# Routing batches of 4, 3 and 3 tiles, weight transposes in the jobs block, and last weights in four loads

## The diff under test

The second batch takes tiles 4 to 6 and the third tiles 7 to 9; the second is chosen inside the loop at tile 8 and counted at tile 9. The normalized rows XH have memory of their own that is freed before `jobs`. The transposes of the combination weights and their copies move from the end of `blend` to the start of `jobs`. `w2` is loaded in four pieces of four experts, at jobs 2, 8, 14 and 20, and ScalarE's loop over the jobs is unrolled.

```diff
-BATCHES = ((0, 4), (4, 8), (8, 10))
+BATCHES = ((0, 4), (4, 7), (7, 10))
...
@@ blend, tensor
                 rest(t)
                 if t == 6:
                     counts(0)
+                if t == NT - 1:
+                    counts(1)
                 turn(t - 1)
             logits(NT - 2)
             turn(NT - 1)
-            counts(1)
             logits(NT - 1)
             counts(2)
-            pe.wait_ge(S["bw_ok"], 1)
-            for t in range(NT):
-                ins = pe.transpose(PS[:, 5 + t // 4, (t % 4) * TN:(t % 4 + 1) * TN], bw[:, t, :, :].rearrange("p j i -> p (j i)"), P["ident"][0:TN, 0:TN])
-            ins.then_inc(S["rT"], 1)
@@ blend, vector
                     place(0)
                 if t == 7:
                     owners(0)
-            choose(1)
+                if t == 8:
+                    choose(1)
+            place(1)
             taken(NT - 2)
-            place(1)
             taken(NT - 1)
             choose(2)
             place(2)
...
-            dve.wait_ge(S["rT"], 1)
-            dve.wait_ge(S["lg_mm"], NT)
-            for q, n in enumerate((500, 500, 250)):
-                dve.tensor_copy(xs[:, 500 * q:500 * q + n], PS[:, 5 + q, 0:n]).then_inc(S["rT_ok"], 1)
@@ jobs
-        onej, jm, rc, rT, ym = P["onej"], P["jm"], P["rc"], P["rT"][0:TN, :], P["ym"][:, 0, :]
+        onej, jm, rc, rT, ym = P["onej"], P["jm"], P["rc"], P["rT"][0:TN, :], spare[0:TN, 2 * D:3 * D]
+        bw = P["bw"].rearrange("p (t j i) -> p t j i", t=NT, j=4)
@@ jobs, tensor
                 pe.sem_inc(S["s_ok"], 1)
+                for t in range(NT):
+                    ins = pe.transpose(PS[:, 5 + t // 4, (t % 4) * TN:(t % 4 + 1) * TN], bw[:, t, :, :].rearrange("p j i -> p (j i)"), P["ident"][0:TN, 0:TN])
+                ins.then_inc(S["rT"], 1)
                 pe.wait_ge(w1_in, 32)
...
-                pe.wait_ge(S["w2_in"], 16)
+                pe.wait_ge(S["w2_in"], 64)
...
+                pe.wait_ge(S["rT_ok"], 3)
                 pe.wait_ge(S["y_ok"], 1)
@@ jobs, vector
+                dve.wait_ge(S["rT"], 1)
+                for q, n in enumerate((500, 500, 250)):
+                    dve.tensor_copy(rT[:, 500 * q:500 * q + n], PS[0:TN, 5 + q, 0:n]).then_inc(S["rT_ok"], 1)
                 with dve.Fori(0, JOBS // JU) as i:
@@ jobs, scalar
-                act.wait_ge(S["xT"], JU + 2)
-                act.dma_start(w2[:, :, :, :], w2t).then_inc(S["w2_in"], 16)
-                with act.Fori(0, JOBS // JU) as i:
-                    for r in range(JU):
-                        act.wait_ge(S["h_mm"], i * JU + (r + 1))
-                        act.wait_ge(S["sum_mm"], i * JU + (r + 2))
-                        act.activation(hh[:, r % 2, :], PS[:, 2 + r % 2, 0:H1], ACT.Silu).then_inc(S["s_ok"], 1)
+                for j in range(JOBS):
+                    if j % JU == 2 and j < 4 * JU:
+                        at = slice(4 * (j // JU), 4 * (j // JU) + 4)
+                        act.dma_start(w2[:, at, :, :], w2t[:, at, :, :]).then_inc(S["w2_in"], 16)
+                    act.wait_ge(S["h_mm"], j + 1)
+                    act.wait_ge(S["sum_mm"], j + 2)
+                    act.activation(hh[:, j % 2, :], PS[:, 2 + j % 2, 0:H1], ACT.Silu).then_inc(S["s_ok"], 1)
```

More of the change, by code:

```diff
@@ L1205, with blend @@
 CONV = """a_ok agg_mm u_ok h_ok turned hT_ok p_mm hi_ok lo_ok sel_mm hx_ok o_mm b_ok x_ok dve var_ok std_ok nm_ok xh_ok xT_ok xs_ok lg_mm
-    lg_ok made oh_ok cum_mm to_ok sub_ok exp_ok bw_ok rT rT_ok"""
-def blend(nc, P, st, A, Ac, X, PS, hs2, hx, rx, dis, wide, gate, gate_in, w1_loads, w1_in, xb):
+    lg_ok made oh_ok cum_mm to_ok sub_ok exp_ok bw_ok"""
+def blend(nc, P, st, A, Ac, X, PS, hs2, hx, rx, dis, wide, rows, gate, gate_in, w1_loads, w1_in, xb):
     S, sel = st.S, P["sel"]
     S["sent"] = st.kept_sem("sent")
-    XH, xs, gw = wide("XH1", [TN, NT, D]), wide("xs1", [128, NT * TN]), wide("gw", [128, KC, NX])
+    xs, gw = wide("xs1", [128, NT * TN]), wide("gw", [128, KC, NX])
     lg, l2, cand, rev = wide("lg1", [TN, NT, NX]), wide("l2", [TN, 4, NX]), wide("cand", [TN, 2, 4, NX]), wide("rev", [TN, 4, NX])
@@ L1221, in blend @@
     onej, jm, rc = wide("onej", [128, JOBS, NX]), wide("jm", [1, JOBS], I32), wide("rc", [128, NX])
+    XH = rows.enter_context(nc.sbuf_tensor("XH1", [TN, NT, D], F32, side="right"))
     bw = P["bw"].rearrange("p (t j i) -> p t j i", t=NT, j=4)
-    P.update(rT=xs, onej=onej, jm=jm, rc=rc, ym=XH)
+    P.update(rT=xs, onej=onej, jm=jm, rc=rc)
     C0, C1, BF, AF, NW, IN, BB, AA, AB, ZZ, GG = range(11)
@@ L1470, in _ @@
             dve.tensor_tensor(bw[:, :, :, 0:4], oh[:, 0, :, :].rearrange("p t (j i) -> p t j i", j=4), oh[:, 1, :, :].rearrange("p t (j i) -> p t j i", j=4), ALU.add).then_inc(S["bw_ok"], 1)
-            dve.wait_ge(S["rT"], 1)
-            dve.wait_ge(S["lg_mm"], NT)
-            for q, n in enumerate((500, 500, 250)):
-                dve.tensor_copy(xs[:, 500 * q:500 * q + n], PS[:, 5 + q, 0:n]).then_inc(S["rT_ok"], 1)
 def jobs(nc, P, X, PS, w1, w1_in, spare, w2t, xb, out):
-    with Stage(nc, P, "mix", "dve2 z_ok w2_in xT xT_ok h_mm s_ok sum_mm mean_ok y_mm y_ok o_mm x_ok out_ok") as st:
+    with Stage(nc, P, "mix", "dve2 z_ok w2_in xT xT_ok h_mm s_ok sum_mm mean_ok y_mm y_ok rT rT_ok o_mm x_ok out_ok") as st:
         S = st.S
         xin = [st.sem(f"xin{r}") for r in range(JU)]
-        onej, jm, rc, rT, ym = P["onej"], P["jm"], P["rc"], P["rT"][0:TN, :], P["ym"][:, 0, :]
+        onej, jm, rc, rT, ym = P["onej"], P["jm"], P["rc"], P["rT"][0:TN, :], spare[0:TN, 2 * D:3 * D]
+        bw = P["bw"].rearrange("p (t j i) -> p t j i", t=NT, j=4)
         xbs, xbT = spare[:, 0:JU * D].rearrange("p (r d) -> p r d", r=JU), spare[:, JU * D:JU * D + 2 * D].rearrange("p (r d) -> p r d", r=2)
@@ L1615, in program @@
         A = A0[0:TN, :, :]
-        right = ExitStack()
-        with sb("asum", [128, NT * 128]) as asum, sb("dis", [TN, NT]) as dis, sb("rx", [NS, N], F32R) as rx, sb("sel", [TN, NT, NS], F32R) as sel, \
+        asum = ctx.enter_context(sb("asum", [128, NT * 128]))
+        right, rows = ExitStack(), ExitStack()
+        with sb("dis", [TN, NT]) as dis, sb("rx", [NS, N], F32R) as rx, sb("sel", [TN, NT, NS], F32R) as sel, \
                 sb("zt", [128, D]) as zt:
@@ L1648, in program @@
                     w1a, w1b = wide("w1a", [128, NX, 2, H1]), flat[:, 0:NX * 2 * H1].rearrange("p (e c n) -> p e c n", e=NX, c=2)
-                    blend(nc, P, st, A, Ac, X, PS, hs2, hx, rx, dis, wide, gate, gate_in, ((w1a[:, :, :, :], w1[:, 0]), (w1b, w1[:, 1])), w1_in, xb1)
+                    blend(nc, P, st, A, Ac, X, PS, hs2, hx, rx, dis, wide, rows, gate, gate_in, ((w1a[:, :, :, :], w1[:, 0]), (w1b, w1[:, 1])), w1_in, xb1)
         for tag in ("sw", "p1"):
             P["held"][tag].close()
+        rows.close()
         jobs(nc, P, X, PS, (w1a, w1b), w1_in, flat[:, NX * 2 * H1:], w2, xb1, out)
```

## The computation

```python
gate_logits = x @ gate_weight.T
top_vals, top_idx = jax.lax.top_k(gate_logits, TOP_K)          # TOP_K = 2
routing_w = jax.nn.softmax(top_vals, axis=-1)
mask = jnp.any(top_idx[:, :, None] == jnp.arange(E)[None, None, :], axis=1)
h = jax.nn.silu(jnp.einsum('td,efd->tef', x, w1))
counts = jnp.sum(mask, axis=0)
h_sum = jnp.einsum('tef,te->ef', h, mask.astype(h.dtype))
h_mean = h_sum / jnp.maximum(counts, 1)[:, None].astype(h.dtype)
y_mean = jnp.einsum('ef,edf->ed', h_mean, w2)
out = jnp.einsum('tk,tkd->td', routing_w, y_mean[top_idx])
```

## Baseline

| what | value |
|---|---|
| median of three runs | 1158.79 us |
| the profiled execution, its own time | 1157.78 us |
| its span in the profile | 1156.0 us |
| mean granted TensorE clock | 0.794 of full speed |
| PE, DVE, ACT, POOL busy | 70%, 50%, 19%, 41% of the span |
| jobs block, steady chain: L1514, L1520, L1507 of one job | 1.73 + 0.35 + 0.48 or 0.49, a step of 2.57 us |
| load of one job's rows (A<-xb, 256 KB), issue to landing | 2.7 us, median |
| scatter batches in blend: first issues on POOL | 956.7 us (tiles 0 to 3), 983.92 us (tiles 4 to 9) |
| copies of the transposed combination weights (L1474) | three, 1.59 us in all, the last ends at 1004.63 us |
| first instruction of the jobs block on DVE (L1557) | 1010.37 us |
| start of the last VectorE addition (L1580) | 1140.36 us |

### Profiler output for the unedited kernel

How to read it: one execution, slowest core, us unless ns; L and a number is a source line. 1 busy time by engine, 2 the same in 40 slices (tenths; PEclk the granted TensorE clock), 3 DMA queues, 4 the chain that set the end, 5 groups by cost and what they waited for, 6 DMA issues and landing times. The chain is left out here.

```text
span 1156.0 us, 13142 instructions
## 1 busy us (share of the span) xinstructions
PE 807.9 (70%) x3451; PEld 572.6 (50%) x3452; DVE 579.0 (50%) x1326; ACT 224.2 (19%) x475; POOL 473.6 (41%) x429
## 2 busy tenths in 40 slices
PE   3534466514786787876778797198999897169994
PEld 2423356502554554554665343145665676159971
DVE  7864444406888787882855232542333255512222
ACT  3341222101113222223321000012111232012210
POOL 1777777767777777774503100303000003400000
PEclk9765555556989898997556899598999998579997
DMA  9222223325655555523602594504400306493302
GB/s 227 79 102 102 104 106 109 109 100 158 162 140 140 136 138 134 137 65 125 281 1 67 150 362 130 172 8 176 152 1 1 147 1 217 107 396 104 100 18 89
DMA packets 75343, 145.98 MB, mean 126 GB/s; under 512 B 17717, under 2 KB 43175, under 8 KB 72493
## 3 DMA queue, kind: packets, MB, share of 16 engines
q1 hardware_dynamic: 47289, 81.93, 22.2%
q0 software_dynamic: 22656, 44.21, 12.6%
q10 hardware_dynamic: 5316, 18.96, 4.7%
HBM read 94.97 MB, written 50.04 MB: 125 GB/s over the span
## 5 line engine op out<-in xcount | busy, mean ns | idle before, releaser
L184 POOL DMA_INDIRECT work<-hv_dram,we x176 | 206.2, 1172 | 62.1 <-issue 53.4
L178 POOL DMA_INDIRECT rec_dram<-we,posI x168 | 171.7, 1022 | 78.0 <-issue 42.4
L501 PE MATMUL PS<-we 128*125 128x500 bf16 x528 | 135.6, 368 | 70.4 <-DVE we L423 41.6
L505 PE MATMUL PS<-we 128*125 128x257 f32 x352 | 115.9, 413 | 25.6 <-DVE we L436 24.9
L501 PEld LDWEIGHTS PS<-we 128*125 128x125 bf16 x528 | 77.2, 149 | 112.8 <-DVE we L423 46.7
L470 PE MATMUL PS<-work 128*128 128x128 f32 x336 | 74.5, 403 | 60.0 <-DVE work L318 51.2
L470 PEld LDWEIGHTS PS<-work 128*128 128x128 f32 x336 | 69.5, 307 | 70.4 <-DVE work L318 58.1
L423 DVE TENSOR_SCALAR we<-iota_h,we 128x1250 bf16<-128x1250 f16 x176 | 94.1, 596 | 0.0
L505 PEld LDWEIGHTS PS<-we 128*125 128x125 f32 x352 | 57.2, 204 | 48.7 <-issue 33.9
L1565 DVE COPY A<-PS 128x512 f32<-128x512 f32 x36 | 24.9, 691 | 79.6 <-PE PS L1507 79.6
L994 PE MATMUL PS<-we,sw_xbT 128*96 128x512 f32 x128 | 59.7, 612 | 0.0
(11 more groups left out here) (363 smaller groups left out, 1412.5 us busy)
## 6 DMA issues: line engine op xcount, KB each, us to landing
we<-rec_dram SPq DMA_DIRECT2D x176, 130.0 KB, 2.2
we<-expert_w_d SPq DMA_DIRECT2D x16, 1024.0 KB, 12.5
xb<-zt SPq DMA_DIRECT2D x1, 9216.0 KB, 26.8
A<-xb SPq DMA_DIRECT2D x36, 256.0 KB, 2.7
w1a<-w_d SPq DMA_DIRECT2D x1, 4096.0 KB, 12.4
A<-w_d SPq DMA_DIRECT2D x1, 4096.0 KB, 15.1
xb<-zt SPq DMA_DIRECT2D x1, 3072.0 KB, 11.0
sw_ebr<-expert_b_d SPq DMA_DIRECT2D x16, 192.0 KB, 4.7
```

The lines of the kernel that those rows point to most:

```text
L178: pool.indirect_dma_start(out=rec_dram, out_offset=bass.IndirectOffsetOnAxis(ap=posI[:, k:k + 1], axis=0), in_=pl[:, g % 4, j, :], in_offs ...
L184: pool.indirect_dma_start(out=G[:, g % RG, j, :], out_offset=None, in_=hv_dram, in_offset=bass.IndirectOffsetOnAxis(ap=rec[:, g % RG, j, R ...
L501: pe.matmul(PS[0:TN, q3, 0:n3], oB[:, g % 4, j, 0:TN], oD[:, g % 2, j, 500 * q3:500 * q3 + n3], start=False, stop=True, skip_group_check=True)
L505: pe.matmul(PS[0:TN, 2, 250:507], oF[:, g % 4, j, :], M[:, g % 2, j, :], start=False, stop=True, skip_group_check=True).then_inc(S["agg_mm ...
```

## On the chip

Run time went down by 1.4%.

The changed kernel takes 1141.68 us (median of four runs, 1137.81 to 1141.99) against 1158.57 us before: a ratio of 0.9857, 95% interval 0.983 to 0.9884. The profiled execution of the changed kernel took 1137.81 us, with a span of 1136.1 us. It is the fastest of the four, so the spans of the two traces lie further apart than the medians do.

What follows compares the result with a forecast made beforehand. Bounds: TensorE in the jobs block until w2's load gets in the way, GpSimd's scatter ahead of it. 1158.8 - 11.5 (stall) - 4.0 (scatters) + 0.6 (moved transposes) = 1143.9 us; forecast 1144, 1138 to 1151 in 8 of 10 cases.

Steps and rivals of the forecast that it cites:

- The stall: Jobs block: w2's 8 MB transfer delays the eighth job's rows; in four pieces no stall is expected, minus 11.5 us.
- No stall beside a piece: Jobs block: a row load wholly behind a 6.1 us piece lands at 8.8 us, within the five-job lead of 12.8.
- The picture of the rows' load standing behind w2's bytes: Jobs block: rows asked for behind w2's load arrive late; 8 MB takes 24.5 us, a quarter of it 6.1.
- The scatters: Ahead of the jobs block: with batches of 4, 3, 3 GpSimd's last scatter starts at 996.3 us, 4.0 us earlier.
- The block of `blend` closes with the scatters' landing: End of blend: it closes once the last scatter lands, some 6.5 us after issue; the transposes are done before, by 1004.63.
- The moved transposes: Start of jobs: VectorE's 1.59 us of copies precede its first row copy, adding about 0.6 us; nothing saved in blend.

## Looking back

### Why the prediction was right, and where its steps were off

The main cause of the 16.9 us is the load of w2, the last layer's second weights. As one transfer of 8 MB it held up a load of 256 KB of rows for which TensorE then waited 9.11 us, and the job behind the wait took 4.82 us instead of 2.57 at a granted clock of 0.55. In four pieces of 2 MB, one every sixth job, the wait is gone: from the start of the third of the 36 jobs to the first product with w2 the kernel takes 92.04 us instead of 103.63. The kernel before with this part alone takes 1146.4 us against 1158.3, and the changed kernel with the one transfer put back 1151.1 us. The second part, 3.25 us, is the scatter batches of 4, 3 and 3 tiles; what is left of the 16.9 is spread between runs, as worked out at the end.

- The stall, forecast at 11.5 us: right. The trace has 11.59 us, and each kernel with the four pieces spaced out a stretch of 92.0 to 92.2 us.
- No stall beside a piece, since a row load would land within 8.8 us against a lead of 12.8: right. No row load of the changed kernel took longer than 7.1 us, and a piece took 7.6 us (6.1 forecast, a quarter of 24.5).
- The picture of the rows' load standing behind w2's bytes: wrong, though the number came out. The prediction had a row load wait for all the bytes asked for before it. With all four pieces issued at once 8 MB stand in the way just the same, and the stretch from the third job to the products grew by 3.4 us, not 11.3; with the 8 MB in one transfer but in runs of 2 KB it did not grow at all (92.02 us), while the load was under way for 32.9 us. What counted was the length of the runs, that is of the contiguous stretch moved as one packet, and the prediction did not have it: it was luck that the cut into four pieces, made for the spacing, also made the packets four times shorter. Pieces spaced out with their runs left at 64 KB were not run. In the kernel before, 18 packets of w2 of 64 KB passed beside 22 packets of rows of 2 KB within 4 us, and 49 beside 49 in the next 8. This is what turns by packets, not by bytes, look like: a row load of 128 packets on 16 engines needs 8 turns, w2 has 8 packets on each engine, so the row load is done when w2 is, 24.5 us later. With packets of 16 KB, 8 turns are a quarter of that, 6.1 us, and with the four pieces at once the two queues moved 154 packets each in 6 us, a load of rows every 5.0 us. The Trainium skill, DMA: Bandwidth & Descriptors, section "Queues, rings and completion order", states that each DMA engine goes round the queues that have work and switches only at a packet's end. The traces agree as far as the long packets go: a row load issued with the one transfer took 24.6 us, one issued beside a single piece of 16 KB packets at most 7.1 us. Beside all four pieces at once the first four row loads took 10.5 to 17.3 us, since they then also queued behind one another. With packets of 2 KB a row load took 6.3 us, but 1340 packets of w2 passed beside 365 of rows, so the turns were not one packet each; why is not shown.
- The scatters, forecast 4.0 us earlier: the term was too large. From the first to the last issue they take 40.28 us instead of 43.54, 3.26 less, and the same 3.25 us separate the changed kernel from the one with the old batches. The first scatter came 3.25 us earlier in the trace of the changed kernel, so its times are moved by that to compare. The second batch came as forecast (974.89 + 3.25 = 978.1 us against 978), the third 0.7 us late (986.31 + 3.25 = 989.6 against 988.9), and that is the whole error of the term. Ahead of the third batch VectorE now places the second batch before it takes the logits of tile 8, and TensorE was idle 2.44 us until they were taken; its matmuls for the last logits then took 1.83 us. Whether this makes the 0.7 us no run separates.
- The block of `blend` closes with the scatters' landing, not with the transposes: borne out. With the transposes back there the kernel takes 1141.45 us against 1141.68, and in all eight kernels that were run the jobs block opens 2.15 to 2.22 us after the last scatter has landed. The last scatter landed 6.4 to 7.9 us after its issue (6.5 forecast).
- The moved transposes, forecast to cost 0.6 us at the start of the jobs: not seen. The first row copy on VectorE came 4.54 us after the start of the block instead of 4.34, 0.2 us later, and the third job began after 7.19 us instead of 7.90. But in other kernels with the transposes at that place it began after 7.19, 7.20, 8.94 and 9.44 us, and without them after 7.90, 8.53 and 8.62. The granted clock at the first products splits them: where four of these products took 1.12 us (full clock) it is 7.19 or 7.20, where they took 2.02 or 2.07 (half) the rest, of which the 9.44 holds a wait of 1.08 us for rows. At half clock the two kernels with the transposes are the slower ones, by 0.3 to 1.5 us, and full clock was seen only with the transposes there. The sign of this term cannot be told from these runs.

Added up, the parts that repeat from kernel to kernel make 11.6 + 3.25 = 14.85 us, a ratio of 0.987, within the measured interval; the forecast had 14.9. That these two agree so closely is luck: the scatters' term was 0.7 us too large, and a cost of 0.6 us for the moved transposes, which no run shows, made up for it. The two profiled spans are 19.9 us apart; the 5 us beyond the 14.85 lie in stretches that differ from run to run whatever the kernel: 3.25 us ahead of the first scatter, 1.24 from the last scatter to the jobs block (that scatter landed after 6.7 us instead of 7.9), 0.71 at the block's start. The 2 us from 14.85 to the median difference of 16.9 are smaller than the interval, about 3 us to each side, and no run gives them a cause.

### What to carry to other kernels

A large background load beside small urgent ones is to be judged by the length of its runs, not by its bytes alone: with runs of 64 KB against rows of 2 KB, a 256 KB load took 24.6 us instead of 2.7, and with runs of 16 KB at most 7.1 us as long as one 2 MB piece at a time was under way, but up to 17.3 us with four. There each small load is served, but one every 5.0 us, so the need of one every 2.57 us decides as well. Cutting the large load into runs of 16 KB took 7.9 of 11.3 us of stall away, spacing the pieces (one every 15.4 us) took the rest, and runs of 2 KB took all of it without any spacing, in a load that was itself a third slower. A gap in the steady step of the bounding engine (here 9.12 us once in 36 jobs) shows such a case at once, and its cost can include a slow restart behind it: after 9.12 us of idle the granted clock was 0.55 over the next job, 2.2 us more, while after 2.03 us of idle (four pieces at once) it stayed at 1.00.

### What the runs showed that was not expected

- The load of w2 ran slower in runs of 2 KB: 32.9 us instead of 24.5 and 23.8 in runs of 64 KB, and it did not matter, since it was wanted only 90 us after its issue.
- TensorE's clock at the start of the jobs block is not the same from kernel to kernel, though the work is. The changed kernel and the one with the batches of before do the same transposes there, after a pause of over 20 us on TensorE. In the changed kernel the stretch from 1005.60 to 1009.81 us, up to the third job, had a granted clock of 0.80; with the batches of before it stayed at 0.50, the lower of the two levels, up to the third job:

```profile
core 0: us, PE busy (x) PEld busy (x) DVE busy (x) ACT busy (x) POOL busy (x), PEclk, DMA share, GB/s
1009.79:1012.90 3.11, 2.77 (x12) 2.38 (x12) 0.82 (x7) 1.28 (x1) 0.00 (x0) 0.50 0.48 170
1012.90:1018.73 5.83, 5.51 (x17) 4.33 (x18) 2.75 (x5) 0.00 (x0) 0.00 (x0) 0.50 0.84 269
1018.73:1110.90 92.17, 90.24 (x561) 82.83 (x560) 25.01 (x37) 13.86 (x36) 0.00 (x0) 1.00 0.47 171
```

From the block's start to the third job these two took 7.19 and 8.94 us. The early rise may be one reason why the profiled run of the changed kernel is the fastest of its four; this is not shown, since the other three have no trace.
